# Reading two banks of exp scores with one ScalarE instruction, in a fused macaron layer

## Chip, cores and metric

The kernel runs on one core of a Trainium2 chip. The metric is the device time of one execution in microseconds (us). In the profile's rows, PE is the matrix engine (TensorE), PEld its weight loads, DVE is VectorE, ACT is ScalarE, POOL is GpSimd and SP is SyncE.

## What is computed

A macaron layer on x of 16 batches x 512 positions x 128 channels, all in fp32:

```
x = x + 0.5 * ffn(layernorm(x))            # silu(gate) * up, then down; hidden size 384
x = x + attention(layernorm(x))            # 16 heads of 8 channels, rotary q and k
x = x + 0.5 * ffn(layernorm(x))
# attention, for each batch and head:
attn = softmax(q @ k.T * 8 ** -0.5)        # 512 x 512 scores
out  = attn @ v
```

The exponentials of the scores, 16 batches x 16 heads x 512 x 512, are the part of the work that the change touches.

## The kernel before

**Tiling.** A batch has 64 score tiles of 128 keys x 512 queries: 4 groups of heads (`GROUPS`), in each 4 key tiles (`T`), in each 4 heads (`hs`). Each tile is computed twice. A "max" matmul gives scores with the queries on the partitions (line 690), and DVE reduces them to the negated row maximum (line 556). The row maxima are transposed and put into the q operand by DMA. Later an "exp" matmul gives the scores with the keys on the partitions, less the maximum (line 678), and ACT writes their exponential into `probs` (line 485). The "pv" matmuls (line 706) then multiply `probs` by v and sum in `pv_ps`.

**Banks of PSUM.** There are 8: three for max scores (`max_ps`), two for exp scores (`exp_ps`), one for `pv_ps`, two for everything else (`dense_ps`). Exp tile n goes into bank n modulo 2, and the matmul waits until `exp_done` says that tile n-2 has been read (line 677). Max tile m goes into bank m modulo 3 and waits for `max_done` in the same way (line 689). ACT waits for `expscore_ready` (line 484) and, at the first head of a key tile, until the pv matmuls have used the old content of `probs` (`pv_done`, line 483).

**Order.** The order of all work is written by hand in `WHEN` and made into one list `PLAN` by `plan()`: each engine runs through the same list in order and picks its own entries. A step holds two exp tiles and two max tiles, in the order exp, max, exp, max; the max tiles run 42 tiles (`LEAD`) ahead of the exp tiles. A batch has 32 such steps (`STEPS`). Since 42 modulo 4 is 2, the four matmuls of a step use four different strips of 32 rows of the matrix engine. Behind the four stand the other entries of the step: every second step a pv entry (8 matmul rows in the profile), and the dense work of this and the neighbouring batches, that is, transposes, qkv, projection, the two feed-forward blocks (gate, up, down). Some entries for DVE and POOL (silu, hid, statistics) have a due time of half a step, and stand between the first and the second exp tile; no entry for ACT does. Dense work waits for its bank through `dense_read`, which ACT or DVE raises after reading it.

**Queues.** SP's DMAs wait for `expscore_ready` when they overwrite q and k operands ("place", line 372), and so count exp matmuls, not reads of ACT. The setup uses `exp_ps` once for transposed weights (lines 654 and 471 to 474).

Of the kernel before, what the change touches and what calls it, by code (L numbers as in the profile page):

```python
# [6 lines left out]
F32 = mybir.dt.float32  # L7
# [3 lines left out]
ACT = mybir.ActivationFunctionType  # L11
AX_X = mybir.AxisListType.X

P = 128
B, L, C = 16, 512, 128
H, D = 16, 8
T = L // P
HID = 384
J = HID // P
# [11 lines left out]
Q_SCALE = float(D) ** -0.5  # L31
N_DENSE = 2
N_MAX = 3
N_EXP = 2
# [84 lines left out]
def macaron_layer(nc, x, qkv_w, qkv_b, proj_w, proj_b, w_gate, w_up, w_down, rope_cos, rope_sin, out):  # L119
    USE, DONE, GATE, STAT = number_uses()  # L120
    GATES = list(GATE)
    with ExitStack() as ctx:
        def sb(name, shape, dt=F32):
            return ctx.enter_context(nc.sbuf_tensor(name, shape, dt))

        def ps(name):
            return ctx.enter_context(nc.psum_tensor(name, [P, L], F32))

        def sem(name):
            return ctx.enter_context(nc.semaphore(name))  # L130
# [8 lines left out]
        probs = sb("probs", [P, T, 4, L])  # L139

        rows_int = probs[:, 1, :, :].rearrange("p h q -> p (h q)")[:, 0:3 * HID].bitcast(I32)
        rows_ffn = probs[:, 2, :, :].rearrange("p h q -> p (h q)")[:, 0:3 * HID]
        rows_qkv = probs[:, 3, 0, :]
        w_hi = {k: sb(f"w_{k}_hi", [P, HID], F32R) for k in ("gate", "up")}
        w_lo = {k: sb(f"w_{k}_lo", [P, HID], F32R) for k in ("gate", "up")}
        w_downT = sb("w_downT", [P, J, C])
        w_qkvT = sb("w_qkvT", [P, 3 * C])
        w_projT = sb("w_projT", [P, C])
# [26 lines left out]
        operand = {k: [sb(f"{k}_op{n}", [P, GROUPS, L], F32R) for n in range(2)] for k in "qk"}  # L175
# [8 lines left out]
        attnT = sb("attnT", [P, L])  # L184

        max_ps = [ps(f"max_ps{k}") for k in range(N_MAX)]
        exp_ps = [ps(f"exp_ps{k}") for k in range(N_EXP)]
        pv_ps = ps("pv_ps")
        dense_ps = [ps(f"dense_ps{k}") for k in range(N_DENSE)]

# [9 lines left out]
        weights_ready = sem("weights_ready")  # L200
# [24 lines left out]
        exp_done = sem("exp_done")  # L225
# [9 lines left out]
        def wait(eng, s, value):  # L235

            if value > 0:
                eng.wait_ge(s, value)
# [5 lines left out]
        def wait_dense(eng, st):  # L244

            eng.wait_ge(dense_ready, DONE[st] + 1)

        def bank(st):
            return USE[st] % N_DENSE

        def wait_read(eng, st):

            eng.wait_ge(dense_read[bank(st)], USE[st] // N_DENSE + 1)  # L253

        def head_strip(hs):
            return slice(STRIP * hs, STRIP * (hs + 1))

        def tile(t):
            return slice(t * P, (t + 1) * P)
# [10 lines left out]
        def program(run, setup=None, first=None):  # L270

            for st in PLAN:
                if setup and st == first:
                    setup()
                run(st)
# [187 lines left out]
        @block.scalar  # L463
        def _(act):
            def setup():

                act.wait_ge(setup_T, 4)
                nc.scalar.copy(w_hi["gate"][:], max_ps[0][:, 0:HID]).then_inc(weights_ready, 1)
                nc.scalar.copy(w_hi["up"][:], max_ps[1][:, 0:HID]).then_inc(weights_ready, 1)

                nc.scalar.mul(w_downT[:], exp_ps[0][:, 0:HID].rearrange("p (j c) -> p j c", j=J), 0.25).then_inc(weights_ready, 1)
                nc.scalar.mul(w_qkvT[:, 0:C], exp_ps[1][:, 0:C], Q_SCALE).then_inc(weights_ready, 1)
                nc.scalar.copy(w_qkvT[:, C:3 * C], exp_ps[1][:, C:3 * C]).then_inc(weights_ready, 1)
                nc.scalar.copy(w_projT[:], exp_ps[1][:, 3 * C:4 * C]).then_inc(weights_ready, 1)

            def run(st):
                what, b, x = st
                if what == "exp":
                    n = TILES * b + x
                    t, hs = divmod(x % (4 * T), 4)  # L480
                    if hs == 0:

                        wait(act, pv_done, n // 4 - T + 1)
                    act.wait_ge(expscore_ready, n + 1)
                    nc.scalar.activation(probs[:, t, hs, :], exp_ps[n % N_EXP][:], ACT.Exp).then_inc(exp_done, 1)  # L485
                elif what in ("xT1", "xT3", "kT", "qT"):
                    k = what[-1] if what[0] == "x" else what[0]
                    wait_dense(act, st)

                    wait(act, split_ready[k], b)  # L490
                    nc.scalar.copy(whole[k][:], dense_ps[bank(st)][:]).then_inc(dense_read[bank(st)], 1)  # L491
                elif what == "xT2":
                    wait_dense(act, st)
                    nc.scalar.copy(xT_2[:], dense_ps[bank(st)][:]).then_inc(dense_read[bank(st)], 1)  # L494
                elif what == "attnT":
                    wait_dense(act, st)
                    nc.scalar.copy(attnT[:], dense_ps[bank(st)][:]).then_inc(dense_read[bank(st)], 1)
                elif what == "qkv":
                    wait_dense(act, st)
                    if x == 0:  # L500

                        wait(act, v_ready, b - 1)
                    nc.scalar.copy(qkv[b % 2][:, x, :], dense_ps[bank(st)][:, 0:3 * C]).then_inc(dense_read[bank(st)], 1)
                elif what == "maxT":
                    wait_dense(act, st)
                    wait(act, maxrows_placed[x], 32 * b)
                    nc.scalar.copy(max_rows[x][:], dense_ps[bank(st)][0:16, :]).then_inc(dense_read[bank(st)], 1)
                elif what == "place" and b == 0:
                    act.wait_ge(split_ready["k"], 1)
                    act.wait_ge(set_once, SET_FIRST)  # L510
                    for part, src in enumerate((hi["k"], lo["k"], hi["k"])):
                        act.dma_start(operand["k"][0][part:P:PARTS, x, :].bitcast(F32),
                                      src[head_strip(x), :].bitcast(F32)).then_inc(placed[x], 16)
                elif what == "oCopy":
                    act.wait_ge(pv_done, 16 * b + 8 * (x + 1))
                    if (b, x) != (0, 0):
                        wait_dense(act, ("oT", b, 0) if x else ("oT", b - 1, 1))
                    nc.scalar.copy(oT[:], pv_ps[:]).then_inc(o_copied, 1)
                elif what.startswith("gate"):
                    wait_dense(act, st)  # L520
                    if GATE[st] >= J:

                        wait_read(act, GATES[GATE[st] - J])
                    nc.scalar.activation(tanh[:, x, :], dense_ps[bank(st)][:], ACT.Tanh, scale=0.5).then_inc(tanh_ready, 1)  # L524

            program(run, setup, ("xT1", 0, 0))

        @block.vector
# [120 lines left out]
        def _(pe):  # L649
# [1 line left out]
            pe.wait_ge(dequantized, 1)  # L651
            pe.wait_ge(weights_in, 16 * 5)
            for n, dst, src in ((J, max_ps[0], rows_ffn[:, 0:HID]), (J, max_ps[1], rows_ffn[:, HID:2 * HID]),
                                (J, exp_ps[0], rows_ffn[:, 2 * HID:3 * HID]), (4, exp_ps[1], rows_qkv)):
                for j in range(n):
                    ins = nc.tensor.transpose(dst[:, tile(j)], src[:, tile(j)], ident[:])
                ins.then_inc(setup_T, 1)
# [7 lines left out]
            def run(st):  # L665
                what, b, x = st
                if st in USE:
                    k = bank(st)

                    wait(pe, dense_read[k], USE[st] // N_DENSE)  # L670
                if what == "exp":
                    n = TILES * b + x
                    g, i = divmod(x, 4 * T)
                    t, hs = divmod(i, 4)
                    if i == 0 and g % 2 == 0:
                        pe.wait_ge(maxrows_placed[g // 2], 32 * (b + 1))
                    wait(pe, exp_done, n - N_EXP + 1)
                    nc.tensor.matmul(exp_ps[n % N_EXP][:], operand["k"][b % 2][head_strip(hs), g, tile(t)],  # L678
                                     operand["q"][b % 2][head_strip(hs), g, :],
                                     start=True, stop=True).then_inc(expscore_ready, 1)  # L680
                elif what == "max":
                    m = TILES * b + x
                    g, i = divmod(x, 4 * T)
                    t, hs = divmod(i, 4)
# [13 lines left out]
                elif what == "pv":  # L698
                    g, t = divmod(x, T)
# [16 lines left out]
                elif what in ("xT1", "xT2", "xT3"):  # L716
                    n = int(what[-1]) - 1
                    pe.wait_ge(hat_ready[n], b + 1)
                    transposes(st, lambda t: x_hat[n][:, t, :])
                elif what.startswith(("gate", "up")):  # L720
                    n = {"1": "1", "2": "3"}[what[-1]]
# [9 lines left out]
                elif what.startswith("down"):  # L731
                    k = bank((what, b, x // 2 * 2))
# [15 lines left out]
                elif what == "proj":  # L748
# [4 lines left out]
                    ins.then_inc(dense_ready, 1)  # L753

            program(run)


# [30 lines left out]
```

## Time and profile before

| | us |
|---|---|
| median of 3 runs | 1121.66 (1121.09 to 1123.1) |
| the profiled execution | 1120.56 |
| its span, first to last instruction | 1118.7 |
| PE busy | 1019.4 (91%) |
| DVE busy | 896.5 (80%) |
| ACT busy | 713.1 (64%), of it 556.5 in 1024 exp reads |
| POOL busy | 526.7 (47%) |

How to read it: the busy time of PE is that of overlapping matmuls with modelled ends, so that 91% isn't PE at its peak. A name such as `probs<-exp_ps` in a row is output<-input, without buffer numbers. In a timeline a row is start, length, engine, line, instruction, count, and, in brackets, how long the engine was idle before it and what released it. Rows with a count above one merge instructions that follow each other.

### The profile page before, as it was taken

What the parts mean: (1) busy time and instruction counts of PE and PEld (TensorE: products, weight loads), DVE (VectorE), ACT (ScalarE), POOL (GpSimd) and SP (SyncE); (2) the same over time, 40 slices, a digit from 0 to 9 for tenths busy, and PEclk for the clock granted to TensorE, in tenths of its full rate; (3) what the DMA queues carried; (4) which work ended last, traced back from release to release, by engine and by line L of the source; (5) the groups of instructions that cost most, each with busy time, mean ns of one, the idle gap of its engine ahead of it and who ended that gap; (6) DMA issues with size and microseconds to landing.
All of it is one profiled execution on the core that took longest, in us unless ns stands there. A gap on an engine that the chain in (4) does not pass through costs nothing. (4 is left out here: it accounts for less than half of the span.)

```text
span 1118.7 us, 18497 instructions
## 1 busy us (share of the span) xinstructions
PE 1019.4 (91%) x6349; PEld 484.0 (43%) x6349; DVE 896.5 (80%) x1869; ACT 713.1 (64%) x1351; POOL 526.7 (47%) x574
## 2 busy tenths in 40 slices
PE   4478989999999999999999999999999999898885
PEld 3234334444444444444444444444444444333333
DVE  4567879888888889888988888898888888888413
ACT  1202767667676767677676767676676767676751
POOL 6444555637281845547272836456372717220200
PEclk9665999999999999999999999999999999999986
DMA  2120202020211102020202111020202011110000
GB/s 62 26 54 1 59 18 59 17 56 17 55 27 47 35 26 56 12 55 26 55 18 55 28 35 47 14 59 20 56 17 55 17 44 29 31 41 11 2 10 10
DMA packets 27325, 38.14 MB, mean 34 GB/s; under 512 B 8096, under 2 KB 9760, under 8 KB 27232
## 3 DMA queue, kind: packets, MB, share of 16 engines
q1 hardware_dynamic: 26656, 36.17, 12.4%
q8 instruction: 51, 0.84, 0.3%
q10 hardware_dynamic: 576, 0.79, 0.3%
q14 instruction: 42, 0.34, 0.1%
HBM read 5.34 MB, written 4.19 MB: 9 GB/s over the span
## 5 line engine op out<-in xcount | busy, mean ns | idle before, releaser
L556 DVE TENSOR_REDUCE neg_max<-max_ps 128x1 f32<-128x512 f32 x1024 | 669.0, 684 | 129.7 <-PE max_ps L690 126.3
L485 ACT ACTIVATE probs<-exp_ps 128x512 f32<-128x512 f32 x1024 | 556.5, 597 | 193.9 <-PE exp_ps L678 192.4
L690 PE MATMUL max_ps<-k_op,q_op 32*128 32x512 f32 x1024 | 326.9, 504 | 8.8 <-DVE neg_max L556 7.8
L678 PE MATMUL exp_ps<-q_op,k_op 32*128 32x512 f32 x1024 | 318.6, 497 | 16.9 <-ACT probs L485 16.8
L706 PE MATMUL pv_ps<-probs,v_aug 128*32 128x512 f32 x2048 | 274.5, 608 | 1.2 <-ACT probs L485 1.2
L678 PEld LDWEIGHTS exp_ps<-q_op,k_op 32*128 32x128 f32 x1024 | 127.0, 182 | 256.4 <-ACT probs L485 181.5
L432 POOL TENSOR_SCALAR var_eps<-mean_var 128x4 f32<-128x4 f32 x48 | 11.2, 233 | 291.1 <-DVE mean_var L620 291.1
L690 PEld LDWEIGHTS max_ps<-k_op,q_op 32*128 32x128 f32 x1024 | 129.9, 184 | 28.1 <-DVE neg_max L556 23.3
L736 PE MATMUL dense_ps<-w_downT,hid 128*128 128x128 f32 x768 | 102.4, 284 | 6.1 <-DVE hid L599 4.5
L736 PEld LDWEIGHTS dense_ps<-w_downT,hid 128*128 128x128 f32 x768 | 91.5, 193 | 21.6 <-issue 15.9
L524 ACT ACTIVATE tanh<-dense_ps 128x512 f32<-128x512 f32 x96 | 57.7, 601 | 64.7 <-PE dense_ps L729 62.7
L458 POOL TENSOR_TENSOR v_aug<-qkv,b_qkv 128x128 f32<-128x128 f32 x64 | 27.8, 467 | 140.1 <-PE pv_ps L706 140.1
L592 DVE SCALAR_TENSOR_TENSOR silu<-tanh,dense_ps 128x512 f32<-128x512 f32 x96 | 65.2, 679 | 25.7 <-ACT tanh L524 25.6
L706 PEld LDWEIGHTS pv_ps<-probs,v_aug 128*32 128x32 f32 x2048 | 40.4, 108 | 64.2 <-issue 58.4
L599 DVE TENSOR_TENSOR hid<-silu,dense_ps 128x512 f32<-128x512 f32 x96 | 65.2, 679 | 1.3
L743 PE MATMUL dense_ps<-w_qkvT,xT 128*128 128x384 f32 x128 | 55.8, 544 | 5.4 <-ACT xT L494 5.4
L434 POOL TENSOR_TENSOR rstd<-var_eps,minus_half 128x4 f32<-128x4 f32 x48 | 49.8, 1037 | 4.0
L287 POOL TENSOR_SCALAR x_hat<-x_in,mean_var,rstd 128x128 f32<-128x128 f32 x60 | 49.3, 836 | 0.6 <-issue 0.6
L287 POOL TENSOR_SCALAR x_hat<-x_ffn,mean_var,rstd 128x128 f32<-128x128 f32 x60 | 46.9, 795 | 3.0 <-issue 3.0
L287 POOL TENSOR_SCALAR x_hat<-x_attn,mean_var,rstd 128x128 f32<-128x128 f32 x60 | 46.9, 795 | 3.0 <-issue 2.8
L327 POOL TENSOR_TENSOR rot_b<-qkv,sin_t 128x512 f32<-128x512 f32 x30 | 44.8, 1517 | 0.0
L662 PE MATMUL dense_ps<-ident,x_hat 128*128 128x128 f32 x192 | 33.1, 297 | 12.5 <-DVE x_hat L287 11.5
(114 smaller groups left out, 1112.0 us busy)
## 6 DMA issues: line engine op xcount, KB each, us to landing
q_op<-q_hi SPq DMA_DIRECT2D x128, 64.0 KB
k_op<-k_hi SPq DMA_DIRECT2D x120, 64.0 KB
x_in<-L_attn_x SPq DMA_DIRECT2D x16, 256.0 KB, 2.6
q_op<-q_lo SPq DMA_DIRECT2D x64, 64.0 KB
out<-y_out SPq DMA_DIRECT2D x16, 256.0 KB, 2.0
k_op<-k_lo SPq DMA_DIRECT2D x60, 64.0 KB
q_op<-zeros SPq DMA_DIRECT2D x64, 16.0 KB
q_op<-max_rows SPq DMA_DIRECT2D x64, 16.0 KB
```

The costliest lines, as they stand in the source:

```text
L287: ins = ns.tensor_scalar(x_hat[n][:, t, :], src[:, t, :], mean_var[n][:, t, 0:1], rstd[n][:, t:t + 1], ALU.subtract, ALU.mult)
L434: nc.gpsimd.tensor_tensor(rstd[n][:], var_eps[n][:], minus_half[:], ALU.pow).then_inc(rstd_ready[n], 1)
L485: nc.scalar.activation(probs[:, t, hs, :], exp_ps[n % N_EXP][:], ACT.Exp).then_inc(exp_done, 1)
L524: nc.scalar.activation(tanh[:, x, :], dense_ps[bank(st)][:], ACT.Tanh, scale=0.5).then_inc(tanh_ready, 1)
L556: nc.vector.tensor_reduce(neg_max[x // PAIR_TILES][:, t, 4 * half + hs:4 * half + hs + 1], max_ps[m % N_MAX][:], AX_X, ALU.max, negate=Tru ...
L592: nc.vector.scalar_tensor_tensor(silu[n % 2][:], tanh[:, x, :], 1.0, dense_ps[k][:], ALU.add, ALU.mult).then_inc(dense_read[k], 1)
L599: nc.vector.tensor_tensor(hid[:, x, :], silu[n % 2][:], dense_ps[k][:], ALU.mult).then_inc(dense_read[k], 1)
L678: nc.tensor.matmul(exp_ps[n % N_EXP][:], operand["k"][b % 2][head_strip(hs), g, tile(t)], operand["q"][b % 2][head_strip(hs), g, :], start ...
L690: nc.tensor.matmul(max_ps[m % N_MAX][:], operand["q"][b % 2][head_strip(hs), g, tile(t)], operand["k"][b % 2][head_strip(hs), g, :], start ...
L706: ins = nc.tensor.matmul(pv_ps[head_strip(hs), :], v_aug[b % 2][:, t, g, hs, :], probs[:, t, hs, :], start=(x % 8 == 0), stop=(x % 8 == 7))
L736: ins = nc.tensor.matmul(dense_ps[k][:, tile(x)], hid[:, j, tile(x)], w_downT[:, j, :], start=(j == 0), stop=(j == J - 1))
L743: nc.tensor.matmul(dense_ps[k][:, 0:3 * C], xT_2[:, tile(x)], w_qkvT[:], start=True, stop=True).then_inc(dense_ready, 1)
```

## The change

`exp_ps` becomes one tensor of two banks. ACT does nothing at an even exp tile; at an odd one it reads both banks with one instruction of 128x2x512, which writes two heads of `probs`, and raises `exp_done` by 2. The wait for `pv_done` moves along to this instruction. PE's wait for `exp_done` is written as before, and is met for both banks at once now.

```diff
--- before.py
+++ after.py
@@ -184,7 +184,8 @@
         attnT = sb("attnT", [P, L])
 
         max_ps = [ps(f"max_ps{k}") for k in range(N_MAX)]
-        exp_ps = [ps(f"exp_ps{k}") for k in range(N_EXP)]
+
+        exp_ps = ctx.enter_context(nc.psum_tensor("exp_ps", [P, N_EXP, L], F32))
         pv_ps = ps("pv_ps")
         dense_ps = [ps(f"dense_ps{k}") for k in range(N_DENSE)]
 
@@ -468,21 +469,24 @@
                 nc.scalar.copy(w_hi["gate"][:], max_ps[0][:, 0:HID]).then_inc(weights_ready, 1)
                 nc.scalar.copy(w_hi["up"][:], max_ps[1][:, 0:HID]).then_inc(weights_ready, 1)
 
-                nc.scalar.mul(w_downT[:], exp_ps[0][:, 0:HID].rearrange("p (j c) -> p j c", j=J), 0.25).then_inc(weights_ready, 1)
-                nc.scalar.mul(w_qkvT[:, 0:C], exp_ps[1][:, 0:C], Q_SCALE).then_inc(weights_ready, 1)
-                nc.scalar.copy(w_qkvT[:, C:3 * C], exp_ps[1][:, C:3 * C]).then_inc(weights_ready, 1)
-                nc.scalar.copy(w_projT[:], exp_ps[1][:, 3 * C:4 * C]).then_inc(weights_ready, 1)
+                nc.scalar.mul(w_downT[:], exp_ps[:, 0, 0:HID].rearrange("p (j c) -> p j c", j=J), 0.25).then_inc(weights_ready, 1)
+                nc.scalar.mul(w_qkvT[:, 0:C], exp_ps[:, 1, 0:C], Q_SCALE).then_inc(weights_ready, 1)
+                nc.scalar.copy(w_qkvT[:, C:3 * C], exp_ps[:, 1, C:3 * C]).then_inc(weights_ready, 1)
+                nc.scalar.copy(w_projT[:], exp_ps[:, 1, 3 * C:4 * C]).then_inc(weights_ready, 1)
 
             def run(st):
                 what, b, x = st
                 if what == "exp":
+                    if x % 2 == 0:
+                        return
                     n = TILES * b + x
-                    t, hs = divmod(x % (4 * T), 4)
-                    if hs == 0:
+                    g, i = divmod(x, 4 * T)
+                    t, hs = divmod(i, 4)
+                    if hs == 1:
 
                         wait(act, pv_done, n // 4 - T + 1)
                     act.wait_ge(expscore_ready, n + 1)
-                    nc.scalar.activation(probs[:, t, hs, :], exp_ps[n % N_EXP][:], ACT.Exp).then_inc(exp_done, 1)
+                    nc.scalar.activation(probs[:, t, hs - 1:hs + 1, :], exp_ps[:], ACT.Exp).then_inc(exp_done, 2)
                 elif what in ("xT1", "xT3", "kT", "qT"):
                     k = what[-1] if what[0] == "x" else what[0]
                     wait_dense(act, st)
@@ -651,7 +655,7 @@
             pe.wait_ge(dequantized, 1)
             pe.wait_ge(weights_in, 16 * 5)
             for n, dst, src in ((J, max_ps[0], rows_ffn[:, 0:HID]), (J, max_ps[1], rows_ffn[:, HID:2 * HID]),
-                                (J, exp_ps[0], rows_ffn[:, 2 * HID:3 * HID]), (4, exp_ps[1], rows_qkv)):
+                                (J, exp_ps[:, 0, :], rows_ffn[:, 2 * HID:3 * HID]), (4, exp_ps[:, 1, :], rows_qkv)):
                 for j in range(n):
                     ins = nc.tensor.transpose(dst[:, tile(j)], src[:, tile(j)], ident[:])
                 ins.then_inc(setup_T, 1)
@@ -675,7 +679,7 @@
                     if i == 0 and g % 2 == 0:
                         pe.wait_ge(maxrows_placed[g // 2], 32 * (b + 1))
                     wait(pe, exp_done, n - N_EXP + 1)
-                    nc.tensor.matmul(exp_ps[n % N_EXP][:], operand["k"][b % 2][head_strip(hs), g, tile(t)],
+                    nc.tensor.matmul(exp_ps[:, n % N_EXP, :], operand["k"][b % 2][head_strip(hs), g, tile(t)],
                                      operand["q"][b % 2][head_strip(hs), g, :],
                                      start=True, stop=True).then_inc(expscore_ready, 1)
                 elif what == "max":
```

## Rows read from the trace of the kernel before

**Rows 1.** Page, part 1: busy us, share of span, instructions of each engine.
```profile
PE 1019.4 (91%) x6349; PEld 484.0 (43%) x6349; DVE 896.5 (80%) x1869; ACT 713.1 (64%) x1351; POOL 526.7 (47%) x574
```

**Rows 2.** Busy time by stage, one batch: PE, PEld, DVE, ACT, POOL; clock; DMA.
```profile
539.50:601.70 62.20, 60.36 (x399) 28.59 (x398) 54.44 (x116) 44.21 (x85) 33.70 (x36) 1.00 0.14 37
```

**Rows 3.** Waits, whole span: who waited for whom, total us, times, longest us.
```profile
ACT probs L485 <- PE exp_ps L678: 192.4, 299, 2.3
PEld exp_ps L678 <- ACT probs L485: 181.5, 346, 1.2
...
DVE neg_max L556 <- PE max_ps L690: 126.3, 209, 2.8
```

**Rows 4.** Groups of ACT's instructions by form: count, busy us, mean ns, idle before.
```profile
L485 ACT ACTIVATE probs<-exp_ps 128x512 f32<-128x512 f32 x1024 | 556.5, 597 | 193.9 <-PE exp_ps L678 192.4
...
L503 ACT COPY qkv<-dense_ps 128x384 f32<-128x384 f32 x64 | 30.4, 475 | 16.6 <-PE dense_ps L743 15.6
L518 ACT COPY oT<-pv_ps 128x512 f32<-128x512 f32 x32 | 18.7, 586 | 7.2 <-PE pv_ps L706 7.2
...
L474 ACT COPY w_projT<-exp_ps 128x128 f32<-128x128 f32 x1 | 0.3, 326 | 0.0
```

**Rows 5.** Timeline of PE, one batch: start us, length us, instruction.
```profile
541.93 1.58 PE L736 MATMUL dense_ps<-w_downT,hid 128*128 128x128 f32 x12
...
547.43 0.49 PE L678 MATMUL exp_ps<-q_op,k_op 32*128 32x512 f32 x1
...
548.85 0.50 PE L678 MATMUL exp_ps<-q_op,k_op 32*128 32x512 f32 x1
...
549.15 0.49 PE L678 MATMUL exp_ps<-q_op,k_op 32*128 32x512 f32 x1
...
550.52 0.50 PE L678 MATMUL exp_ps<-q_op,k_op 32*128 32x512 f32 x1
551.05 0.49 PE L690 MATMUL max_ps<-k_op,q_op 32*128 32x512 f32 x1
...
552.47 0.50 PE L678 MATMUL exp_ps<-q_op,k_op 32*128 32x512 f32 x1
...
557.51 0.49 PE L690 MATMUL max_ps<-k_op,q_op 32*128 32x512 f32 x1
...
567.29 0.49 PE L678 MATMUL exp_ps<-q_op,k_op 32*128 32x512 f32 x1
...
568.56 0.49 PE L678 MATMUL exp_ps<-q_op,k_op 32*128 32x512 f32 x1
...
570.29 0.49 PE L678 MATMUL exp_ps<-q_op,k_op 32*128 32x512 f32 x1
...
575.40 0.50 PE L729 MATMUL dense_ps<-3_hi,w_up_hi 128*128 128x512 f32 x1
...
579.09 0.49 PE L678 MATMUL exp_ps<-q_op,k_op 32*128 32x512 f32 x1
...
580.82 0.50 PE L678 MATMUL exp_ps<-q_op,k_op 32*128 32x512 f32 x1
```

**Rows 6.** Timeline of ACT, same batch.
```profile
548.01 1.09 ACT L485 ACTIVATE probs<-exp_ps 128x512 f32<-128x512 f32 x2 [0.94 <-PE exp_ps L678]
549.38 1.09 ACT L485 ACTIVATE probs<-exp_ps 128x512 f32<-128x512 f32 x2 [0.29 <-PE exp_ps L678]
```

**Rows 7.** Timeline of DVE, same batch.
```profile
551.20 3.12 DVE L556 TENSOR_REDUCE neg_max<-max_ps 128x1 f32<-128x512 f32 x5
```

**Rows 8.** Timeline of PE in the first and the last batch.
```profile
117.64 0.49 PE L678 MATMUL exp_ps<-q_op,k_op 32*128 32x512 f32 x1
...
119.06 0.49 PE L678 MATMUL exp_ps<-q_op,k_op 32*128 32x512 f32 x1
...
1078.41 0.99 PE L678 MATMUL exp_ps<-q_op,k_op 32*128 32x512 f32 x2 [0.37 <-ACT probs L485]
...
1080.33 0.49 PE L678 MATMUL exp_ps<-q_op,k_op 32*128 32x512 f32 x2
```

## What I expect

> **What bounds the kernel now.** I read the page's list of engines first. PE is busy 91% of the span, DVE 80%, ACT 64% [rows 1]. In the batch from 539.5 to 601.7 us, one of a dozen alike, ACT has 44.2 us of work in 62.2 and DVE 54.4 [rows 2]. So ACT, the engine whose instruction is changed, has about 18 us of slack per batch, and making its work cheaper buys nothing by itself. What matters is who waits for it.
>
> The view of waits says that next. ACT waits 192.4 us for exp scores, and PE's weight loads for exp scores wait 181.5 us in 346 places for ACT to give a bank back [rows 3]. That is a loop: PE fills a bank, ACT empties it, PE fills it again. DVE waits 126.3 us for max scores, so it too has slack on average [rows 3].
>
> Then the timelines. A pair of steps of the plan issues exp, max, exp, max. The four matmuls use four different row strips and run side by side when nothing holds one of them; I call them a quad. At 547.43 a quad starts whole. The next one is split: its first exp starts at 548.85, as soon as ACT has finished with the first bank, and its second at 549.15 when ACT has finished with the second [rows 5]. ACT's two reads ran from 548.01 to 549.10 [rows 6]. Three constants come out: from the start of a whole quad to ACT's start 0.58 to 0.59 us (548.01 - 547.43), ACT's pair 1.09 us, from ACT's end to PE's start 0.05 us (549.15 - 549.10).
>
> **What the change removes and adds.** ACT's 1024 instructions become 512 of twice the length. Two back to back take 1.09 us. The price of the long one is not in the trace, so I bound it. Steady copies of 384 and 512 columns take 475 and 586 ns, 0.87 ns a column; added to the exp's 597 ns for 512 more columns this gives 1.04 us. The setup copy of 128 columns (326 ns) against that of 512 gives 0.68 to 0.70 ns a column, so 0.95 us at the low end [rows 4]. The high ends are 1.09 us, if joining saves nothing, and 2 x 597 ns = 1.19 us, if crossing from one bank to the next costs a whole start. I take 1.04 us, from the steady copies, which are the nearest rows. ACT gets back about 0.05 us per pair, 25 us in all, but in its slack.
>
> The change also moves the two release points together. Now PE gets the first bank after the first read, 0.49 us ahead of the second; afterwards it gets both at the end of the long read. Nothing else moves: the read stands in ACT's queue where the second one stood, with no other ACT work between the two, the probability-times-value matmuls already wait for the second read, SyncE's waits count exp matmuls only, and setup reads the same banks. The waiting instruction on PE is the first exp of a quad, and queued behind it are the quad's first max, its second pair, and all dense work. But that dense work stands behind the second exp already, which waits for the second read today. So a quad that is split today does not finish later because of its own first half; it only starts whole where its second half starts now. **The loss is one quad later**: ACT can't begin before both scores are there, so the loop from one quad to the next becomes strictly serial, 0.59 + 1.04 + 0.05 = 1.68 us. Today a whole quad is followed by a second exp after 1.72 us (549.15 - 547.43), so this gets 0.04 better; but a split one has given ACT a head start, and the next follows after 1.37 us (550.52 - 549.15) or 1.27 (568.56 - 567.29) [rows 5].
>
> A rule of the Trainium skill, in the page Perfetto Trace Analysis, section Optimizing Tensor Performance, speaks against this change. It says that independent matmul groups should rotate through PSUM banks so that the emptying of one overlaps the filling of the next. By that rule each short step loses all of the overlap; row by row below, part of the loss is covered. The same page, section Optimizing Scalar/DVE Operations, says that grouping helps if the engine is saturated and that breaking up can help if it isn't but leaves bubbles elsewhere; by rows 2 and 3 ACT is the second case.
>
> **The sum over a steady batch.** I walk from quad to quad, each new start being the latest of: the previous start + 1.68 (ACT), PE's own work, and DVE's hold.
> - 539.5 to 543.4: one step of 1.42 us, fixed by PE's work, becomes 1.68, +0.2; it ends in the down projection at 541.93 [rows 5], which comes later than the quad's end because it waits for a product of DVE. Swallowed, 0.
> - 547.43 to 551.05: the next quads come at 549.11 and 550.79 instead of 549.15 and 550.52. But today the second max of that quad is held until 551.05 by DVE [rows 5], which works five reductions without a gap from 551.20 [rows 7]. Swallowed, 0.
> - 552.47 to 557.51: three steps, 3 x 1.68 = 5.04, which lands exactly on 557.51, where the second max is again held by DVE [rows 5]. 0.
> - 565.5 to 572.3: first -0.08 (from 565.5 to 567.29, two ACT reads shortened by 0.05, behind copies), then the step of 1.27 from 567.29 to 568.56 becomes 1.68, and that of 1.73 to 570.29 becomes 1.68 [rows 5]: -0.08 + 0.41 - 0.05 = +0.28.
> - 572 to 576: a gain of 0.04 is given back at 575.40, where the up projection waits for DVE [rows 5]. 0.
> - 579.09 to 580.82: 1.73 becomes 1.68 [rows 5], -0.05. The rest is PE's own work or waits that move along.
>
> So +0.28 - 0.05 = +0.23 us per steady batch, 12 of them from 166 to 912.8: +2.8 us.
>
> **The edges.** Batches 0, 13, 14 and 15 have less dense work. There steps alternate, 1.43 us (PE's work hides behind ACT's head start) and 1.66 (ACT). I count 20 short steps, the first from 117.64 to 119.06, the last from 1078.90 (the second exp of the merged row at 1078.41, its end 1079.40 less 0.50) to 1080.33 [rows 8]. Each grows by 0.24: +4.8. Three more are shorter still and grow by 1.1 together; some 14 steps after whole quads give back 0.04 each, -0.6. Sum +5.3 us. The rest of the span, before 105.8 and after 1085.9, has no such reads and moves along.
>
> Together 2.8 + 5.3 = +8.1 us on the profiled execution's 1120.56 (span 1118.7, 1.9 around it), so 1128.7. The median of the runs is 1.1 above the profiled execution: 1121.7 + 8.1 = 1129.8, about **1129.5 us**, +0.7%. TensorE's clock is not part of the sum: nothing is added to or taken from its work.
>
> **How the price enters.** Walking again with other lengths: at 1.09 us (loop 1.73) DVE's holds no longer cover the runs of short steps, the steady batch gives +0.83, the edges +7.5: 12 x 0.83 + 7.5 = +17.5. At 1.19 the steady batch gives about +2.1 and the edges +12: +37. At 0.95 (loop 1.60) the steady batch gives -0.10 and the edges +2.3: +1.
>
> The page ScalarE: Activation LUTs of the Trainium skill, section What ACT_TABLE_LOAD costs, has 186 ns + 0.833 ns a column; as an estimate by it 1.04 us, and by it the sum would be the same +8.
>
> **Rivals.**
> - *It does not pay at all on ACT, or is not joined* (read at 1.09 us or more, or split again into two with one release): 1121.7 + 17.5 = 1139, up to 1158. For it: bank crossings are nowhere in the trace. Against it: the column slope of the copies. Chance 0.15.
> - *Hidden anyway, or a short read*: 0.95 us, or DVE holds cover the edges as they do the steady batch. +1 us, 1122 to 1123. For it: DVE's 54.4 us of 62.2 and two holds seen. Against it: DVE has the same work in the edges' quads and less dense work, so holds are rarer. Chance 0.16.
> - *Faster*: the lengthened steps are all covered by DVE's or PE's holds, and only the steps after whole quads remain, each shorter by what joining saves. Six of these per batch, 1.72 to 1.66: 6 x 0.06 x 16 = -6 us, 1115.5. It decides if the read is at most about 0.93 us, so that even a run of loops (1.57) stays under PE's and DVE's pace. For it: joining certainly saves ACT time; against it: the 1.27 us step at 568.56 and the 20 edge steps have no hold of DVE in the trace. Chance 0.12.
> - *My forecast*, read 1.02 to 1.06 us, own range 1126 to 1134: 0.55. The last 0.02 lies above all.
>
> **How the numbers follow.** About 0.2% is what a measurement of this kernel can tell from no change. Slower: the forecast, the first rival and the rest, 0.72. Same: the second, 0.16. Faster: 0.12. The range takes in the reads from 0.95 to 1.09 us and the second rival, with some room below, 1119 to 1140; it leaves out most of the faster case and the tail above.
>
> **What would show it.** After the change: 512 ACT rows 128x1024 (or 128x2x512) of about 1.04 us; whole quads everywhere, no first exp ahead of its second; steps never under 1.68 us; the steady batch 62.4 us, the last two batches longer by some 1.5 us each. PE's idle time before exp loads on ACT falls in number and stays in total. Wrong would be: a read of 1.09 us or more (then +17), a steady batch unchanged or shorter (then DVE's holds covered 568.56 too), or edge steps that stay at 1.43.

## The result and the profile after

The changed kernel takes 1161.96 us (median of 4 runs, 1159.17 to 1165.65) against 1122.38 for the kernel before (1121.09 to 1123.35). The ratio is 1.0356, 95% interval 1.0331 to 1.0381: about 40 us slower, where I had forecast 8. The profiled execution took 1165.65 us with a span of 1163.7, the slowest of the four; its span is 45.0 us longer than that of before.

Page of the changed kernel (busy time; granted clock in 40 slices; two groups). The exp read is line 489 now, the exp matmul line 682.

```profile
PE 984.1 (85%) x6349; PEld 456.1 (39%) x6349; DVE 900.1 (77%) x1869; ACT 688.5 (59%) x839; POOL 526.4 (45%) x574
...
PEclk9755989999999999999999999999999999797786
...
L489 ACT ACTIVATE probs<-exp_ps 128x1024 f32<-128x1024 f32 x512 | 524.7, 1025 | 279.2 <-PE exp_ps L682 277.5
...
L682 PEld LDWEIGHTS exp_ps<-q_op,k_op 32*128 32x128 f32 x1024 | 101.4, 186 | 332.8 <-ACT probs L489 253.0
```

ACT's 512 long reads take 1025 ns each, and are 524.7 us where the 1024 short ones were 556.5 [rows 4]. So the instruction is cheaper by 0.06 us a pair, as the change intends. PE's busy share went from 91% [rows 1] to 85%: it idles more.

Waits of the changed kernel, to be held against [rows 3].

```profile
ACT probs L489 <- PE exp_ps L682: 277.5, 386, 2.6
PEld exp_ps L682 <- ACT probs L489: 253.0, 275, 1.7
DVE neg_max L560 <- PE max_ps L694: 163.4, 274, 2.6
...
PE exp_ps L682 <- ACT probs L489: 95.0, 201, 1.3
```

ACT waits 277.5 us for scores instead of 192.4. PE's loads wait 253.0 us for ACT in 275 places instead of 181.5 in 346. The 95.0 us under PE itself (16.8 before) are mostly the same waits seen a second time: in the trace, 170 of these 201 places belong to a matmul whose weight load waited for ACT as well. DVE waits 163.4 us for max scores instead of 126.3, as its scores come from quads that start later.

Timeline of PE in the changed kernel, the first exp of each quad in the same steps of the same batch as in [rows 5]. 562.69 answers to 547.43, 573.18 to the quad whose last max started at 557.51; 582.98, 584.82 and 586.55 answer to 567.29, 568.56 and 570.29.

```profile
562.69 0.50 PE L682 MATMUL exp_ps<-q_op,k_op 32*128 32x512 f32 x1
...
564.45 0.50 PE L682 MATMUL exp_ps<-q_op,k_op 32*128 32x512 f32 x1 [0.26 <-ACT probs L489]
...
566.19 0.49 PE L682 MATMUL exp_ps<-q_op,k_op 32*128 32x512 f32 x1 [0.65 <-ACT probs L489]
...
567.95 0.50 PE L682 MATMUL exp_ps<-q_op,k_op 32*128 32x512 f32 x1
...
569.68 0.49 PE L682 MATMUL exp_ps<-q_op,k_op 32*128 32x512 f32 x1
...
571.44 0.50 PE L682 MATMUL exp_ps<-q_op,k_op 32*128 32x512 f32 x1 [0.25 <-ACT probs L489]
...
573.18 0.49 PE L682 MATMUL exp_ps<-q_op,k_op 32*128 32x512 f32 x1 [0.65 <-ACT probs L489]
...
582.98 0.50 PE L682 MATMUL exp_ps<-q_op,k_op 32*128 32x512 f32 x1 [0.29 <-ACT probs L489]
...
584.82 0.47 PE L682 MATMUL exp_ps<-q_op,k_op 32*128 32x512 f32 x1 [0.49 <-ACT probs L489]
...
586.55 0.50 PE L682 MATMUL exp_ps<-q_op,k_op 32*128 32x512 f32 x1 [0.23 <-ACT probs L489]
```

ACT in the same stretch:

```profile
563.38 1.02 ACT L489 ACTIVATE probs<-exp_ps 128x1024 f32<-128x1024 f32 x1 [0.98 <-PE exp_ps L682]
565.12 1.02 ACT L489 ACTIVATE probs<-exp_ps 128x1024 f32<-128x1024 f32 x1 [0.72 <-PE exp_ps L682]
...
566.87 1.02 ACT L489 ACTIVATE probs<-exp_ps 128x1024 f32<-128x1024 f32 x1 [0.25 <-PE exp_ps L682]
568.61 1.02 ACT L489 ACTIVATE probs<-exp_ps 128x1024 f32<-128x1024 f32 x1 [0.71 <-PE exp_ps L682]
```

Here every quad's two exp matmuls start together; in batches 1 to 12 they do so in 371 of 384 steps, against 252 before. From a quad's start to the read is 0.69 and 0.67 us at 562.69 and 564.45, the read takes 1.02, and PE starts 0.05 later: six steps from 562.69 to 573.18 take 10.49 us, 1.75 each. Before, the same stretch took 557.51 - 547.43 = 10.08.

Busy time by stage, one row per stretch (PE, PEld, DVE, ACT, POOL with instruction counts; the three last numbers are granted clock, DMA share, GB/s). Changed kernel: one steady batch, then the last two.

```profile
555.00:618.40 63.40, 57.41 (x396) 26.71 (x396) 54.55 (x117) 42.61 (x52) 33.67 (x36) 1.00 0.14 36
998.60:1065.60 67.00, 53.22 (x330) 20.47 (x331) 48.62 (x91) 37.54 (x41) 7.96 (x12) 0.81 0.12 30
1065.60:1131.20 65.60, 53.34 (x284) 20.19 (x284) 22.52 (x48) 36.33 (x40) 6.27 (x8) 0.79 0.02 5
```

The last two batches in the kernel before:

```profile
972.30:1028.70 56.40, 51.05 (x332) 21.41 (x332) 48.01 (x92) 38.95 (x74) 7.97 (x12) 1.00 0.14 36
1028.70:1085.80 57.10, 51.82 (x284) 21.66 (x284) 22.79 (x48) 38.36 (x72) 6.27 (x8) 0.93 0.02 6
```

From the first exp of each batch to that of the next (batch 15 ends 1.2 us after its last quad starts), both timelines give this account of the 45.0 us:

| stretch | before, us (clock) | after, us (clock) | difference |
|---|---|---|---|
| before the first exp | 105.8 | 108.9 | +3.1 |
| batch 0 | 60.3 (0.95) | 65.4 (0.90) | +5.1 |
| batches 1 to 12 | 746.7 (1.00) | 761.7 (1.00) | +15.0 |
| batch 13 | 59.5 (1.00) | 62.5 (0.97) | +3.0 |
| batch 14 | 56.4 (1.00) | 67.0 (0.81) | +10.6 |
| batch 15 | 57.1 (0.93) | 65.6 (0.79) | +8.5 |
| after it | 32.9 | 32.5 | -0.4 |

A third of the loss is in the steady batches, 1.25 us each, at full clock. Most of the rest is at the edges, and there TensorE's granted clock fell too. The 3.1 us before the first exp are not the change's: this stretch holds the same setup work in all kernels, and in the profiles of the first and third experiments below, whose edits touch nothing ahead of the first exp either, it took 106.5 and 108.1 us.

### The profile page after: what moved, and what is told of

Read it like the earlier page. It is cut to its first block and busy times, and to the rows that moved or that the text cites. A ratio compares the mean times of both kernels' runs of the same rounds, so it can differ in the third digit from the quotient of the medians.

```text
span 1163.7 us, 18245 instructions
## 1 busy us (share of the span) xinstructions
PE 984.1 (85%) x6349; PEld 456.1 (39%) x6349; DVE 900.1 (77%) x1869; ACT 688.5 (59%) x839; POOL 526.4 (45%) x574
## 5 line engine op out<-in xcount | busy, mean ns | idle before, releaser
L560 DVE TENSOR_REDUCE neg_max<-max_ps 128x1 f32<-128x512 f32 x1024 | 670.8, 683 | 166.9 <-PE max_ps L694 163.4
L489 ACT ACTIVATE probs<-exp_ps 128x1024 f32<-128x1024 f32 x512 | 524.7, 1025 | 279.2 <-PE exp_ps L682 277.5
L682 PE MATMUL exp_ps<-q_op,k_op 32*128 32x512 f32 x1024 | 266.2, 508 | 99.0 <-ACT probs L489 95.0
L710 PE MATMUL pv_ps<-probs,v_aug 128*32 128x512 f32 x2048 | 284.2, 628 | 1.2 <-ACT probs L489 1.2
L694 PE MATMUL max_ps<-k_op,q_op 32*128 32x512 f32 x1024 | 273.8, 515 | 8.9 <-DVE neg_max L560 8.6
L682 PEld LDWEIGHTS exp_ps<-q_op,k_op 32*128 32x128 f32 x1024 | 101.4, 186 | 332.8 <-ACT probs L489 253.0
L694 PEld LDWEIGHTS max_ps<-k_op,q_op 32*128 32x128 f32 x1024 | 104.2, 188 | 23.0 <-DVE neg_max L560 19.1
```

The lines of the kernel that those rows point to most:

```text
L489: nc.scalar.activation(probs[:, t, hs - 1:hs + 1, :], exp_ps[:], ACT.Exp).then_inc(exp_done, 2)
L560: nc.vector.tensor_reduce(neg_max[x // PAIR_TILES][:, t, 4 * half + hs:4 * half + hs + 1], max_ps[m % N_MAX][:], AX_X, ALU.max, negate=Tru ...
L682: nc.tensor.matmul(exp_ps[:, n % N_EXP, :], operand["k"][b % 2][head_strip(hs), g, tile(t)], operand["q"][b % 2][head_strip(hs), g, :], st ...
L694: nc.tensor.matmul(max_ps[m % N_MAX][:], operand["q"][b % 2][head_strip(hs), g, tile(t)], operand["k"][b % 2][head_strip(hs), g, :], start ...
L710: ins = nc.tensor.matmul(pv_ps[head_strip(hs), :], v_aug[b % 2][:, t, g, hs, :], probs[:, t, hs, :], start=(x % 8 == 0), stop=(x % 8 == 7))
```

## The experiments

Theory A: the loss is the loop that became serial (quad, both scores, read, quad), and at the edges TensorE's clock on top of it, which I put down to PE's longer idle times. Theory B: the read that spans two banks is itself what costs. Theory C: the clock at the edges has little price.

### The two halves of the waiting, with two reads as before

The change makes ACT start later (it waits for both scores) and PE start later (it waits for both reads). Each can be had alone, with two reads of 512 columns. Only the release together (line 677 of before):

```diff
-                    wait(pe, exp_done, n - N_EXP + 1)
+                    wait(pe, exp_done, n - n % 2)
```

> Kernel before, with two reads of 512 columns as before; only TensorE's first exp matmul of a pair also waits for the second read. Theory A (the loss is the serial loop: start of a quad, both scores, both reads, next quad): the loop is 0.59 + 1.09 + 0.05 = 1.73 us, about that of the changed kernel, so most of the loss is there without any long read: a steady batch of 63.3 to 63.5 us and 1150 to 1165 us in all. Theory B (the long read of two banks itself is what costs): no long read, so within 3 us of before.

Measured: 1147.64 us, ratio 1.0244 (1.0219 to 1.0269), steady batch 63.1 us (here and below, from the first exp of a batch to that of the next, in the profile's timeline). Only the late start (line 484 of before):

```diff
-                    act.wait_ge(expscore_ready, n + 1)
+                    act.wait_ge(expscore_ready, n + 2 - n % 2)
```

> Kernel before, with two reads and two releases; only ScalarE's first read of a pair also waits for the second score. Theory A: the first exp of a quad still goes out early and leaves the second alone with half a quad, so the loop is about 0.53 + 1.09 + 0.05 = 1.67 us: between before and changed, steady batch 62.3 to 63.2 us, 1125 to 1150 us in all. Theory B: no long read, within 3 us of before.

Measured: 1142.91 us, ratio 1.0200 (1.0180 to 1.0221), steady batch 63.0 us. And both edits:

> Both of the last two edits together: the changed kernel's waits, but with two reads of 512 columns in place of one of 1024. Theory A: loop 0.655 + 1.086 + 0.053 = 1.79 us against 1.73 for the changed kernel, so it is slower than the changed kernel by 0.06 us in the 10 to 13 steps of each batch that ScalarE sets, 10 us or more: 1170 to 1180 us. Theory B: the long read is the cost, so it is faster than the changed kernel.

Measured: 1168.3 us, ratio 1.0420 (1.0385 to 1.0456), steady batch 63.7 us. The totals lie a few us below my figures for the first and third (and the first one's steady batch 0.2 us below), the order is that of theory A. Release together, PE and ACT:

```profile
560.86 0.49 PE L678 MATMUL exp_ps<-q_op,k_op 32*128 32x512 f32 x1
...
561.39 1.09 ACT L485 ACTIVATE probs<-exp_ps 128x512 f32<-128x512 f32 x2 [0.58 <-PE exp_ps L678]
...
562.53 0.50 PE L678 MATMUL exp_ps<-q_op,k_op 32*128 32x512 f32 x1
```

Both late, PE and ACT:

```profile
559.53 0.49 PE L678 MATMUL exp_ps<-q_op,k_op 32*128 32x512 f32 x1
...
560.15 1.08 ACT L485 ACTIVATE probs<-exp_ps 128x512 f32<-128x512 f32 x2 [0.78 <-PE exp_ps L678]
...
561.29 0.50 PE L678 MATMUL exp_ps<-q_op,k_op 32*128 32x512 f32 x1 [0.27 <-ACT probs L485]
```

With the release alone ACT starts 561.39 - 560.86 = 0.53 us after the quad, and the next quad follows 1.67 us after this one. With both edits it is 560.15 - 559.53 = 0.62, and the next follows after 1.76. (Over all steady steps the medians to ACT's start are 0.59 and 0.63.)

Theory B falls as the main cause: no kernel of these three has a long read, and they lose 22 to 47 us. The third has the changed kernel's waits and the old instructions, and is the slowest: its interval lies just above that of the changed kernel (1.0331 to 1.0381), and its steady batch is 63.7 us against 63.5. So joining the instructions does bring something, some 6 us in all and 0.25 in a steady batch, and the two waits that come with it take over 45. It brings less than the 0.06 us per pair that the shorter read suggests, because the long read also starts later: the median start after a quad is 0.63 us here and 0.665 in the changed kernel, for the same wait for the second score.

### The order of the four matmuls

In the changed kernel, `plan()` puts both exp tiles of a step ahead of both max tiles:

```diff
+        for n in (2 * step, 2 * step + 1):
+            if 0 <= n < B * TILES:
+                out.append(("exp", *divmod(n, TILES)))
         for n in (2 * step, 2 * step + 1):
             if n % 2:
                 out += at.get(step - 0.5, [])
-            if 0 <= n < B * TILES:
-                out.append(("exp", *divmod(n, TILES)))
```

> Changed kernel, with the four matmuls of a step issued exp, exp, max, max in place of exp, max, exp, max. In the changed kernel ScalarE starts 0.65 to 0.67 us after a quad starts, where I had taken 0.59 from the first of two reads. Theory A (the matmuls of a quad end one after another, some 0.03 us apart, so that the second score in third place comes 0.07 us after the first): ScalarE starts 0.035 us earlier after each quad, the loop is 1.70 us, the steady batch 0.3 to 0.5 us shorter than 63.44, 5 to 10 us less in all. Theory B (the start of a read that spans two banks takes 0.07 us more): ScalarE's start stays at 0.65 us and the time stays.

Measured: 1146.35 us, ratio 1.0235 (1.0210 to 1.0260); steady batch 63.3 us. PE (the two exps are one merged row now), ACT, and the stretch of batch 14:

```profile
563.01 0.50 PE L683 MATMUL exp_ps<-q_op,k_op 32*128 32x512 f32 x2
...
564.72 0.50 PE L683 MATMUL exp_ps<-q_op,k_op 32*128 32x512 f32 x2
```

```profile
563.64 1.02 ACT L490 ACTIVATE probs<-exp_ps 128x1024 f32<-128x1024 f32 x1 [0.68 <-PE exp_ps L683]
```

```profile
990.80:1049.60 58.80, 44.98 (x330) 18.36 (x331) 48.56 (x92) 37.29 (x41) 8.00 (x12) 1.00 0.13 34
```

ACT starts 563.64 - 563.01 = 0.63 us after the quad, and the loop here is 1.71. Over all steady steps the median from the quad's start to ACT's start is 0.665 us in the changed kernel and 0.631 in this one. The semaphore events in the trace say where it comes from: in the changed kernel the four completions of a quad are 0.034 us apart although the rows start within 0.01 us of each other, the first 0.51 us after the start, and the second exp's, in third place, 0.068 after the first's. Here it is in second place, 0.034 after the first's, and ACT starts 0.034 earlier. So the wait for the second score explains one half of the late start, 0.589 to 0.626 (the run with both edits); the other half, 0.626 to 0.665, comes with the long instruction itself. Its number of columns is not the reason, as the read of 768 columns below starts after 0.663; what in it is, no run separates. The steady batches gain less than expected (0.15 us each, 2 in all). The total gains 15.6 us against the changed kernel (14.4 when each is held against the runs of the kernel before that were taken with it), more than the 5 to 10 expected, and most of that is at the edges: batch 14 takes 58.8 us at clock 1.00, against 67.0 at 0.81.

### Where the loss lies

Long reads in batches 1 to 12 only, or in the others only:

```diff
+                    if b not in JOINED:
+                        if hs == 0:
+                            wait(act, pv_done, n // 4 - T + 1)
+                        act.wait_ge(expscore_ready, n + 1)
+                        nc.scalar.activation(probs[:, t, hs, :], exp_ps[:, n % N_EXP, :], ACT.Exp).then_inc(exp_done, 1)
+                        return
```

> Long reads in batches 1 to 12 only, two single reads with two releases in 0, 13, 14 and 15. Theory A: the inner batches lose 1.2 us each as in the changed kernel, 15 us in all, and the edges nothing: 1136 to 1138 us. If the edges' loss depended on what the inner batches do, more.

> The reverse: long reads in batches 0, 13, 14 and 15 only. Theory A: no loss inside, and the other 25 us at the edges: 1143 to 1150 us. I had forecast 5 to 8 us for the edges from the loop alone; the rest would be TensorE's clock, which falls to half in stretches of batches 14 and 15 in the changed kernel where it stayed full before, and the granted clock of these batches shows it.

Measured: inner only 1138.82 us, ratio 1.0146 (1.0113 to 1.0180); edges only 1136.63 us, ratio 1.0112 (1.0081 to 1.0144). The inner part is what the account says, 15.8 us. The edges alone cost 13.6, less than the 20 or more that I expected. The two sum to 29.4 us, and the whole change costs 40. So some 10 us come only when both are there; by the intervals it could be 5 to 16. In the profile of "edges only" batch 14 took 62.3 us at clock 0.95, in that of the changed kernel 67.0 at 0.81. The clock fell further there; whether and why the slower inner batches bring that about, these runs don't show.

### The clock, tried with more work for TensorE

Every max matmul of batches 0, 1, 13, 14 and 15 issued twice, in the changed kernel and in the one before:

```diff
+                    if b in (0, 1, 13, 14, 15):
+                        nc.tensor.matmul(max_ps[m % N_MAX][:], operand["q"][b % 2][head_strip(hs), g, tile(t)],
+                                         operand["k"][b % 2][head_strip(hs), g, :],
+                                         start=True, stop=True)
```

> Changed kernel, with every max matmul of batches 0, 1, 13, 14 and 15 issued twice into the same bank (the same result), which fills TensorE's idle time there and uses row strips that the exp matmuls do not. Theory A (half of the edges' loss is the half clock): the granted clock of batches 14 and 15 rises from 0.81 and 0.79 towards 1.0, and these batches get shorter by 3 to 8 us each in spite of the added work; the total falls to 1145 to 1158 us. Theory C (the clock there is an effect without a cost, or chance): the total stays or rises by the added work, 1160 to 1185 us.

> The same doubling of max matmuls in the kernel before, as the control for the added work. Its clock was full in these batches save the end, so both theories expect the added work to cost little or something: 1120 to 1140 us, never less than 1115.

Measured: 1197.41 us, ratio 1.0669 (1.0639 to 1.0698), and 1146.95 us, ratio 1.0215 (1.0181 to 1.0249). Both are above what either theory gave. The second matmul uses the same strip as the first, and the quads took longer: batch 13 took 67.8 us at clock 1.00 instead of 62.5 at 0.97. This decides nothing on the clock.

A filler that stands where PE idles is the better test. It goes ahead of PE's wait for ACT, 256 columns only, into the max bank that is overwritten next:

```diff
+                    if n % 2 == 0 and b in (0, 13, 14, 15):
+                        m = n + LEAD
+                        wait(pe, max_done, min(m - N_MAX + 1, B * TILES))
+                        nc.tensor.matmul(max_ps[m % N_MAX][:, 0:256], operand["k"][b % 2][head_strip(m % 4), g, tile(t)],
+                                         operand["k"][b % 2][head_strip(m % 4), g, 0:256], start=True, stop=True)
```

> Changed kernel with one extra matmul of 256 columns just before TensorE's wait for ScalarE in each step of batches 0, 13, 14 and 15. It goes into the max bank that is overwritten next, so it changes no result; it stands where TensorE is idle 0.3 to 0.65 us in most steps there. Theory A (half of the edges' loss is TensorE's clock, which falls because TensorE idles more): the granted clock of batches 14 and 15 rises from 0.81 and 0.79 to 0.90 or more and the total falls by 5 to 15 us, to 1147 to 1157 us. Theory C (the clock has little price there): same or slower, 1160 to 1175 us.

> The same extra matmul in the kernel before, as the control: there the clock was full in batch 14 and 0.93 in batch 15, so there is little clock to win and the matmul stands ahead of steps with less idle time: 1119 to 1135 us, most likely some us slower than before.

Measured: 1156.02 us, ratio 1.0316 (1.0301 to 1.0332), about 6 us under the changed kernel (4 when each is held against its own runs of the kernel before, and the two intervals just touch), and 1129.89 us, ratio 1.0076 (1.0051 to 1.0101), 9 us over the kernel before. Batches 14 and 15 of the changed kernel with the filler:

```profile
999.10:1059.10 60.00, 50.66 (x362) 22.59 (x363) 48.70 (x92) 37.42 (x41) 8.00 (x12) 1.00 0.13 34
1059.10:1121.30 62.20, 53.76 (x315) 22.63 (x315) 22.60 (x48) 36.13 (x40) 6.30 (x8) 0.87 0.02 5
```

Batch 14 is at full clock, with 32 matmuls more, and takes 60.0 us instead of 67.0; batch 15 has 0.87 and 62.2 us instead of 0.79 and 65.6. In the same profile batch 0 got longer, 69.4 us at 0.86 instead of 65.4 at 0.90. This is one profile of each kernel, but the mean granted clock of the four runs agrees: 0.949 to 0.952 with the filler, 0.934 to 0.944 without. So a higher clock goes with shorter batches here, against theory C. But that more work keeps the clock up is not shown: in the kernel before the same filler left a lower clock, 0.950 to 0.956 against 0.957 to 0.962, and the order exp, exp, max, max had batch 14 at full clock with no filler.

What half a clock costs can be read inside the changed kernel. First exps of quads in batch 14, at half clock from 1000.89 and at full clock from 1013.23, and below them, from the changed kernel with the filler, the two that answer to 1002.93 and 1006.57, at full clock:

```profile
1000.89 0.79 PE L682 MATMUL exp_ps<-q_op,k_op 32*128 32x512 f32 x1
...
1002.93 0.79 PE L682 MATMUL exp_ps<-q_op,k_op 32*128 32x512 f32 x1 [1.24 <-ACT probs L489]
...
1006.57 0.79 PE L682 MATMUL exp_ps<-q_op,k_op 32*128 32x512 f32 x1
...
1013.23 0.49 PE L682 MATMUL exp_ps<-q_op,k_op 32*128 32x512 f32 x1 [0.35 <-ACT probs L489]
...
1014.98 0.50 PE L682 MATMUL exp_ps<-q_op,k_op 32*128 32x512 f32 x1 [0.26 <-ACT probs L489]
```

```profile
1002.56 0.50 PE L687 MATMUL exp_ps<-q_op,k_op 32*128 32x512 f32 x1 [1.13 <-ACT probs L489]
...
1004.58 0.50 PE L687 MATMUL exp_ps<-q_op,k_op 32*128 32x512 f32 x2
```

A step that is the bare loop is 2.04 us at half clock and 1.75 at full: the matmul rows are 0.79 us long instead of 0.49. That is 0.14 us lost for each us at half clock. A step that PE's own work fills loses more: the one from 1002.93 to 1006.57, with a quad, the pv matmuls and transposes end to end, takes 3.64 us at half clock, and 2.02 at full (1004.58 - 1002.56). Theory C falls for these batches.

Over a whole run the two mix. The four runs of the changed kernel differ by it: clock 0.934 with a span of 1163.7 us, 0.938 with 1160.7, 0.941 with 1159.4, 0.944 with 1157.3. The levels are 1.2 and 2.4 GHz, so the time at the lower one is twice the missing share of the span, 153.6 us in the first run and 129.6 in the last: 24 us more of it went with 6.4 more, or 0.27 us each. Batch 14 agrees: 25.5 us at the lower clock, and 7.0 us more than with the filler. Four runs are few; the same line through the runs of the kernel before, 14 on one chip and 13 on another, gives 0.35 and 0.15.

### The length of the read alone

Changed kernel, the read cut to 384 columns of each bank; the last quarter of the probabilities is not computed after the first 16 tiles, so this time is not that of the full work:

```diff
-                    nc.scalar.activation(probs[:, t, hs - 1:hs + 1, :], exp_ps[:], ACT.Exp).then_inc(exp_done, 2)
+                    c = L if (b, g) == (0, 0) else 384
+                    nc.scalar.activation(probs[:, t, hs - 1:hs + 1, 0:c], exp_ps[:, :, 0:c], ACT.Exp).then_inc(exp_done, 2)
```

> Changed kernel, with the long read cut to 384 of the 512 columns of each bank after the first 16 tiles (the last quarter of the probabilities is stale; part of the work is left out), so that only the length of the read changes, by 256 columns. By the 1025 ns for 1024 columns and the 597 for 512 it takes 0.81 us. Theory A (serial loop): the loop is 0.655 + 0.81 + 0.053 = 1.52 us, below the kernel before's 1.72 after a whole quad and near its average of short steps, so it is at or below the kernel before: steady batch 61 to 62.3 us, 1100 to 1125 us. If something other than the loop through ScalarE's read made the changed kernel slow, it stays above 1145.

Measured: 1120.1 us, ratio 1.0000 (0.9988 to 1.0011), steady batch 61.9 us. ACT's reads by form:

```profile
L490 ACT ACTIVATE probs<-exp_ps 128x768 f32<-128x768 f32 x504 | 409.0, 812 | 290.4 <-PE exp_ps L683 287.6 <-issue 0.3
```

A read of 812 ns gives a loop of about 1.53 us, and that is where the serial loop breaks even with the two separate ones. A read of all the columns would have to be a fifth faster.

### A third bank

Kernel before, `N_EXP = 3`, `N_MAX = 2`:

> Kernel before with three banks for exp scores and two for max scores in place of two and three. It asks whether a third exp bank would be worth more than the third max bank. Theory A: ScalarE's loop vanishes, but the max loop becomes tight: 0.54 us of matmul, two reductions at 0.60 spacing and the release make about 1.9 us per step, more than DVE's slack allows where silu and other work stand between: 1140 to 1200 us. If ScalarE's loop were the main limit of the kernel before, it would be faster than 1121.

Measured: 1217.88 us, ratio 1.0865 (1.0814 to 1.0916). The time is above my 1140 to 1200. Its waits:

```profile
DVE neg_max L556 <- PE max_ps L690: 223.1, 300, 3.7
...
PEld max_ps L690 <- DVE neg_max L556: 138.8, 257, 4.4
PEld exp_ps L678 <- ACT probs L485: 130.1, 199, 1.7
```

PE's loads for exp scores wait 130.1 us instead of 181.5 [rows 3], but those for max scores now wait 138.8 us for DVE, and DVE 223.1 us for them. The bank is worth more where it was. None of the eleven experiments that do all the work beats the kernel before.

## Why the prediction was wrong

**What bounds the kernel, and the direction.** The reading of waits ahead of busy shares held: ACT's exp reads are busy 32 us less and the kernel became slower. That the two release points move together and ACT loses its head start is what the two half edits show, at 2.4% and 2.0%.

**The price of the read.** Forecast 1.04 us from the steady copies, measured 1.025. The rival that put it at 1.09 or more had the wrong cause.

**The step that failed first: "from the start of a whole quad to ACT's start 0.58 to 0.59 us".** That is the time to the first of two reads, which needs only the first score. The long read needs the second, whose score comes 0.068 us later though both matmul rows start together; with two short reads that wait for it ACT starts after 0.626 us. The long read itself starts later still, after 0.665 us. So the loop is 0.665 + 1.025 + 0.05 = 1.74 us and not 1.68. The rows of before can't show the first part, as the second score arrives there before or while ACT reads the first; but the semaphore events in that same trace have the two completions of a whole quad 0.068 us apart, and I priced the wait for the second from the arrival of the first. The second part stands in no row of before.

**"Swallowed" at 547 to 557.5.** At 1.68 the three steps landed exactly on DVE's hold at 557.51, and I counted zero. With 1.75 they pass it: +0.41 us in this stretch. A sum that comes out exactly at the edge of a cover has no cover left for an error, and I took it at its face. Likewise 567.29 to 570.29, 3.00 us before, was forecast as 3.36 and is 586.55 - 582.98 = 3.57. The steady batch came out at +1.25 us instead of +0.23, the twelve at +15.0 instead of +2.8. My table for a loop of 1.73 gave +0.83, so even with the right loop I would have been a third short.

**"TensorE's clock is not part of the sum: nothing is added to or taken from its work."** This was an error of about the same size. The work is the same, but in batches 14 and 15 the clock was at its lower level for longer. As an estimate from the 0.27 above: the profiled execution of the changed kernel had 153.6 us at the lower clock, that of before 91.7 (clock 0.959), so 62 more, some 17 us; with 0.15 to 0.35 it would be 9 to 22. About 7 of the 62 lie before the first exp, where the change has no part. With 15.0 for the steady batches, about 13 of the 45.0 us are left for the loop at the edges, where I had 5.3 (and 7.5 for a loop of 1.73). Batch 14 at full clock with the filler gives 60.0 - 56.4 = 3.6 of this. So of the 36.9 us that the sum missed in this profile, about 20 are the loop, 12 of them in the steady batches, and 17 the clock; against the median of the runs the sum missed 31.5. Why the clock stayed lower is open: longer idle times of PE fit, but no run shows them to be the cause.

**The rivals.** The faster one needed a read of 0.93 us; even 0.81 us only gives a tie. The hidden one was refuted by the steady batches. The first rival's range, up to 1158, also ended below the 1162 measured. My range ended at 1140, the forecast case's at 1134; both left the clock out.

The rule of the Trainium skill cited in the prediction, in the page Perfetto Trace Analysis, section Optimizing Tensor Performance, that matmul groups should rotate through PSUM banks, holds here: the trace agrees, with 253.0 us of PE loads waiting for ACT instead of 181.5. So does the section Optimizing Scalar/DVE Operations of the same page: ACT was not saturated, and grouping lost. The formula in the page ScalarE: Activation LUTs, section What ACT_TABLE_LOAD costs, gives 1.04 us for the long read, as an estimate; the measured 1.025 decides.

## What to carry to other kernels

Joining two reads makes sense only if there are more banks than one read takes; with two banks and a read of both, producer and consumer take turns. To price such a join, write out the loop as matmul to the last operand's completion, start of the joined read, read, release, and compare it with every step of the schedule, not with the average; where the sum just meets a cover, count it as uncovered. And where a change stretches the same TensorE work in batches that have little of it, allow for its clock in the range: in this case it went both ways with small edits, and could be priced only afterwards.

## What was not expected

- Four matmuls on different row strips, whose rows start within 0.01 us and last the same, raise their semaphores 0.034 us apart in the order of issue. Putting the two that ACT needs first took 15.6 us off the changed kernel, of which only about 2 lie in the steady batches.
- A joined read of two banks starts 0.038 us later than the first of two short reads that wait for the same score.
- A loss of 1.25 us per batch in the inner batches and 13.6 us at the edges alone become 40 us together, not 29.
- With one extra matmul per step, 256 columns wide, batch 14 was shorter by 7 us in the profile, at the higher clock; in the kernel before, the same matmul went with a lower clock over the whole run.
